# Attention denominators spread over 128 partitions by transfers before one short reciprocal, with the first stage unrolled

**Trace summary.** How to read it: one execution, slowest core, us unless ns; L and a number is a source line. 1 busy time by engine, 2 the same in 40 slices (tenths; PEclk the granted TensorE clock), 3 DMA queues, 4 the chain that set the end, 5 groups by cost and what they waited for, 6 DMA issues and landing times.

```text
span 547.1 us, 9692 instructions
## 1 busy us (share of the span) xinstructions
PE 485.5 (89%) x3314; PEld 370.0 (68%) x3314; DVE 395.0 (72%) x704; ACT 329.1 (60%) x503; POOL 185.6 (34%) x193
## 2 busy tenths in 40 slices
PE   4789999999999998885059999999999999999993
PEld 3343454445454454353058999999999999999993
DVE  3753958798889878676657677876877778777861
ACT  1546666566756554341067687776767777687760
POOL 6950242445443535134401322322132232322311
PEclk9889999999999999586559999999999999999998
DMA  6732011030301011111296677667757775676400
GB/s 172 228 115 77 20 42 55 27 111 21 115 36 51 19 60 39 40 39 48 96 338 224 220 277 234 224 207 251 254 189 230 255 252 193 209 271 232 139 21 19
DMA packets 56330, 77.25 MB, mean 141 GB/s; under 512 B 9162, under 2 KB 47179, under 8 KB 56288
## 3 DMA queue, kind: packets, MB, share of 16 engines
q1 hardware_dynamic: 52272, 65.51, 37.0%
q0 software_dynamic: 4016, 11.20, 5.8%
HBM read 65.50 MB, written 11.77 MB: 141 GB/s over the span
## 4 chain that ended last, share of the span: by engine, by line
PE 42%; DMA 2%; DVE 2%; ACT 2%; issue 1%; SPq 1%; POOL 0%; POOLq 0%
PE O L1426 19%; PE S L1413 15%; PE T L1413 8%; DMA g<-bins 2%; DVE h_l L1351 1%; PE X L1399 1%; ACT h_h L1311 1%; ACT h_f L1307 1%; DVE w_l L1333 0%; POOL out L1276 0%; DVE xe L1346 0%; SPq L1250 0%; SPq L297 0%; SPq L298 0%; DVE o L1365 0%
## 5 line engine op out<-in xcount | busy, mean ns | idle before, releaser
L1276 POOL DMA_INDIRECT out<-o,o_idx x39 | 65.1, 1670 | 208.9 <-DVE o L1365 166.3
L1426 PE MATMUL O<-w_h,h_h 128*128 128x256 f32 x312 | 91.7, 294 | 1.0 <-DVE h_l L1351 0.5
L1426 PE MATMUL O<-w_h,h_l 128*128 128x256 f32 x312 | 88.2, 283 | 0.0
L1426 PE MATMUL O<-w_l,h_h 128*128 128x256 f32 x312 | 88.1, 283 | 0.0
L1413 PE MATMUL S<-xeT_h,w_h 128*128 128x256 f32 (+1 forms) x240 | 67.8, 283 | 2.1 <-DVE xeT_l L1356 2.1
L1413 PE MATMUL S<-xeT_l,w_h 128*128 128x256 f32 (+1 forms) x240 | 68.1, 284 | 0.0
L1413 PE MATMUL S<-xeT_h,w_l 128*128 128x256 f32 (+1 forms) x240 | 68.0, 283 | 0.0
L1351 DVE TENSOR_TENSOR h_l<-h_f,h_h 128x512 fp32r<-128x512 f32 x78 | 51.9, 688 | 20.9 <-ACT h_h L1311 20.9
L1338 DVE TENSOR_TENSOR w_l<-w_raw,w_h 128x2048 fp32r<-128x2048 f32 x23 | 52.7, 2289 | 14.2 <-ACT w_h L1298 14.2
L1426 PEld LDWEIGHTS O<-w_h,h_h 128*128 128x128 f32 x312 | 59.5, 191 | 3.4 <-DVE h_l L1351 2.7
L1426 PEld LDWEIGHTS O<-w_l,h_h 128*128 128x128 f32 x312 | 59.7, 191 | 0.0
(11 more groups left out here) (184 smaller groups left out, 1112.6 us busy)
## 6 DMA issues: line engine op xcount, KB each, us to landing
w_raw<-W SPq DMA_DIRECT2D x46, 1024.0 KB, 6.7
g<-bins SPq DMA_DIRECT2D x16, 260.0 KB, 3.0
xt<-x SPq DMA_DIRECT2D x8, 512.0 KB, 4.6
pay<-x SPq DMA_DIRECT2D x8, 512.0 KB, 3.5
bins<-padding POOLq DMA_DIRECT2D x2, 1170.0 KB, 7.7
mi<-mask SPq DMA_DIRECT2D x8, 128.0 KB, 4.5
miT<-maskT SPq DMA_DIRECT2D x8, 128.0 KB, 2.7
g<-bins SPq DMA_DIRECT2D x7, 130.0 KB, 2.1
```

What stands on the lines that cost most here:

```text
L1276: pool.indirect_dma_start(out=out_rows, out_offset=bass.IndirectOffsetOnAxis(ap=o_idx[b.h][:, t:t + 1], axis=0), in_=o_sb[b.h][:, t, :], i ...
L1426: mm = pe.matmul(O[t][:, 0:H], hh[b.h][:, f, z], ww[b.h][:, f, :], start=(f == 0 and n == 0), stop=(f == FC - 1 and n == 2))
```

**Old kernel.**

| what | value |
|---|---|
| median of 3 runs | 550.32 us (544.03 to 550.5) |
| profiled execution | 548.83 us, span 547.1 us, granted clock 0.936 |
| TensorE matmuls busy | 485.5 us (89%) |
| VectorE busy | 395.0 us (72%) |
| ScalarE busy | 329.1 us (60%) |
| GpSimd busy | 185.6 us (34%) |
| `RECIPROCAL rden<-den`, 128x512, x16 | 53.5 us, 3344 ns each |
| `TENSOR_TENSOR ctxn<-cn,rden` (12 of 16) | 11.1 us, 927 ns each |
| second stage, 280 to 547 us | TensorE busy 256.35 of 267 us |

**Computes.**

```python
x = x + tanh(g_xattn) * attn(layernorm(x), ctx, mask)      # 16 heads, softmax over 64 keys, out projection Wo
# softmax: p = exp(scores - max); ctx = (p @ v) / sum(p)
x = x + tanh(g_ffn) * moe(layernorm(x))                    # route = sigmoid(x @ Wr + br), argmax expert
# expert: gelu(x @ W1[e]) @ W2[e], times the largest route value
```

**Modification.** Per block, the 16 distinct rows of sums (in 8 partitions x 1024) are now copied by a transfer into a tile `den_c` of 128x64. VectorE takes one reciprocal of it. A transfer writes the result to a buffer in memory, `sums_d`, and another reads it back with each row repeated on 16 partitions into `rden`, 128x1024. Both halves of a block are then multiplied together, later in the block's life: `context` needs all of the block's sums. `cn` is doubled. The projection runs in one pass, and it moves behind `values(b, 2)` (and, at the end of the pipeline, behind `values(b, 3)`) in TensorE's order. VectorE does `maxes(a, 0)` and `maxes(a, 1)` ahead of the context, and `maxes(a, 2)` behind `norm2_stats`. SyncE issues the three new transfers behind the load of the rows, and the key mask behind them. The loop is unrolled, so that every count in a wait is a constant.

```diff
-def run_blocks(eng, step):
-
-
-
-    step(Blk(0, 0), None, None, None, None)
-    step(Blk(0, 1), Blk(0, 0), None, None, None)
-    step(Blk(1, 0), Blk(0, 1), Blk(0, 0), None, None)
-    step(Blk(1, 1), Blk(1, 0), Blk(0, 1), Blk(0, 0), None)
-    with eng.Fori(0, B - 2) as i:
-        step(Blk(i + 2, 0), Blk(i + 1, 1), Blk(i + 1, 0), Blk(i, 1), Blk(i, 0))
-        step(Blk(i + 2, 1), Blk(i + 2, 0), Blk(i + 1, 1), Blk(i + 1, 0), Blk(i, 1))
-    step(None, Blk(B - 1, 1), Blk(B - 1, 0), Blk(B - 2, 1), Blk(B - 2, 0))
-    step(None, None, Blk(B - 1, 1), Blk(B - 1, 0), Blk(B - 2, 1))
-    step(None, None, None, Blk(B - 1, 1), Blk(B - 1, 0))
-    step(None, None, None, None, Blk(B - 1, 1))
+
+
+def run_blocks(step):
+
+    blocks = [Blk(k) for k in range(NBLK)]
+    for k in range(NBLK + 4):
+        step(*(blocks[i] if 0 <= i < NBLK else None for i in (k, k - 1, k - 2, k - 3, k - 4)))
...
+    sums_d = nc.dram_tensor("sums_d", (2, NH // 2, HC * BLK), f32, kind="Internal").ap()
...
-        rden = sb("rden", [P, BLK], f32, A)
-        cn = sb("cn", [P, HC, BLK], f32, A)
+        rden = sb("rden", [P, HC, BLK], f32, A)
+        den_c = sb("den_c", [P, NH * BLK // P], f32, A)
+        rden_c = sb("rden_c", [P, NH * BLK // P], f32, A)
+        cn = [sb(f"cn{i}", [P, HC, BLK], f32, A) for i in range(2)]
...
+                def denominators(c):
+
+                    sp.wait_ge(s["den_ready"], 8 * (c.k + 1))
+                    sp.dma_start(den_c[:], den[0:P:DK, :, :]).then_inc(den_col[c.h], 16)
+                    sp.wait_ge(s["rden_col"], c.k + 1)
+                    sp.dma_start(sums_d[c.h].rearrange("h (q n) -> (h q) n", n=NH * BLK // P), rden_c[:])\
+                      .then_inc(sums_out[c.h], 16)
+                    sp.wait_ge(sums_out[c.h], 16 * (c.m + 1))
+                    wait(sp, s["ctx_done"], HC * c.k)
+                    sp.dma_start(rden[:].rearrange("p c n -> p (c n)"),
+                                 sums_d[c.h].unsqueeze(1).broadcast_to([NH // 2, DK, HC * BLK]))\
+                      .then_inc(rden_in[c.h], 16)
+
                 def step(n, a, b, c, d):
-                    if n is not None and not (isinstance(n.k, int) and n.k == 0):
-                        load(n)
+                    later = n is not None and n.k > 0
+                    if later:
+                        load_x(n)
+                        load_token_mask(n)
                     if c is not None:
                         load_rows(c)
+                        denominators(c)
+                    if later:
+                        load_key_mask(n)
...
-                    if g % 2 == 0:
-                        wait(act, s["ctx_done"], 2 * (b.k - 1) + g // 2 + 1)
+                    if g == 0:
+                        wait(act, den_col[1 - b.h], 16 * (b.m + b.h))
+                        wait(act, s["ctx_done"], HC * (b.k - 1))
                     act.copy(den[v:v + 64, g // 2, :], O[g % 2][r:r + 64, :]).then_inc(s["den_ready"], 1)
-                    act.copy(cn[v:v + 64, g // 2, :], O[g % 2][v:v + 64, :]).then_inc(s["den_ready"], 1)
+                    act.copy(cn[b.h][v:v + 64, g // 2, :], O[g % 2][v:v + 64, :]).then_inc(s["den_ready"], 1)
...
-                cch = Chain(dve, s["chain_ctx"], 1)
-
-                def context(b, c):
-
-                    cch.begin(HC * b.k + c)
-                    dve.wait_ge(s["den_ready"], 8 * b.k + 4 * c + 4)
-                    wait(dve, s["ctx_done"], 2 * b.k + c)
-                    cch.link(dve.reciprocal(rden[:], den[:, c, :]))
+                def reciprocals(b):
+                    dve.wait_ge(den_col[b.h], 16 * (b.m + 1))
+                    wait(dve, sums_out[1 - b.h], 16 * (b.m + b.h))
+                    dve.reciprocal(rden_c[:], den_c[:]).then_inc(s["rden_col"], 1)
+
+                def context(b):
+                    dve.wait_ge(s["den_ready"], 8 * (b.k + 1))
+                    dve.wait_ge(rden_in[b.h], 16 * (b.m + 1))
                     wait(dve, s["wo_done"], T * b.k)
-                    dve.tensor_tensor(ctxn[:, c, :], cn[:, c, :], rden[:], ALU.mult).then_inc(s["ctx_done"], 1)
+                    for c in range(HC):
+                        dve.tensor_tensor(ctxn[:, c, :], cn[b.h][:, c, :], rden[:, c, :], ALU.mult)\
+                           .then_inc(s["ctx_done"], 1)
...
                 def step(n, a, b, c, d):
                     if b is None and c is not None:
 
-                        context(c, 1)
+                        reciprocals(c)
                         first(n, d)
+                        context(c)
                         residual(c)
                         norm2_stats(c)
                         slots_and_q_lo(d, None)
@@ -889,26 +899,26 @@
                     if n is not None or d is not None:
                         first(n, d)
                     if c is not None:
-                        context(c, 1)
+                        reciprocals(c)
                     if a is not None or d is not None:
                         slots_and_q_lo(d, a)
+                    if a is not None:
+                        maxes(a, 0)
+                        maxes(a, 1)
                     if c is not None:
+                        context(c)
                         residual(c)
                         norm2_stats(c)
                     if a is not None:
-                        maxes(a, 0)
+                        maxes(a, 2)
                     if c is not None:
                         mean2(c)
                     if a is not None:
-                        maxes(a, 1)
-                        maxes(a, 2)
                         maxes(a, 3)
-                    if b is not None:
-                        context(b, 0)
...
-                        if t == 0:
+                        if t == 2:
...
                 def project(b):
-                    pe.wait_ge(s["ctx_done"], 2 * b.k + 1)
-
-                    k = min(b.k + 2, NBLK) if isinstance(b.k, int) else b.k + 2
-                    pe.wait_ge(s["max_done"], HC * T * k)
-                    pe.wait_ge(s["mx_ready"], k)
-
-                    for c in range(HC):
-                        if c == 1:
-                            pe.wait_ge(s["ctx_done"], 2 * b.k + 2)
-                        for t in range(T):
+                    pe.wait_ge(s["ctx_done"], 2 * b.k + 2)
+
+                    last = b.k + 2 >= NBLK
+                    pe.wait_ge(s["max_done"], HC * T * NBLK if last else HC * T * (b.k + 2) + 2 * HC)
+                    pe.wait_ge(s["mx_ready"], NBLK if last else b.k + 2)
+
+                    for t in range(T):
+                        for c in range(HC):
                             mm = pe.matmul(SC[t // 2][:, (t % 2) * H:(t % 2 + 1) * H], ctxn[:, c, t * P:(t + 1) * P], wo[:, c, :],
                                            start=(c == 0 and t % 2 == 0), stop=(c == 1 and t % 2 == 1),
                                            skip_group_check=True)
-                            if c == 1:
-                                mm.then_inc(s["wo_done"], 1)
+                        mm.then_inc(s["wo_done"], 1)
...
                         key_scores(b, 2)
+                    if a is not None:
+                        token_scores(a, 0)
+                    if b is not None:
+                        values(b, 1)
+                        key_scores(b, 3)
+                    if a is not None:
+                        token_scores(a, 1)
+                    if b is not None:
+                        values(b, 2)
+                    if b is not None and a is None:
+                        values(b, 3)
                     if c is not None:
                         project(c)
                     if d is not None and b is None and c is not None:
                         ranks(d)
-                    if b is not None:
-                        values(b, 1)
-                    if a is not None:
-                        token_scores(a, 0)
-                    if b is not None:
-                        key_scores(b, 3)
-                    if a is not None:
-                        token_scores(a, 1)
-                    if b is not None:
-                        values(b, 2)
+                    if a is not None:
+                        token_scores(a, 2)
                     if c is not None:
                         turn_x1(c)
                     if a is not None:
-                        token_scores(a, 2)
-                    if b is not None and a is None:
-                        values(b, 3)
+                        token_scores(a, 3)
                     if c is not None:
                         logits(c)
-                    if a is not None:
-                        token_scores(a, 3)
```

More of the change, by code:

```diff
@@ L39, with __init__, wait @@
 class Blk:
[L42 to L50, removed]
+    def __init__(self, k):
+        self.k, self.m, self.h = k, k // 2, k % 2
+def wait(eng, sem, value):
+    if value > 0:
         eng.wait_ge(sem, value)
```

(143 more changed lines are left out.)

13 lines of the change are left out of this document (6 added, 7 removed).

**Estimate beforehand.** TensorE was taken to bound the middle of the first stage. At most 4 us won in the steady part against about 16 us lost at the pipeline's end made +12 us: 562 us, range 546 to 575.

**Effect.** New time over old: 1.0965, so slower.

The changed kernel takes 601.23 us (median of four runs, 597.62 to 604.95) against 549.46 us for the kernel before, measured beside it. The ratio is 1.0965, with a 95% interval of 1.0863 to 1.1066: slower by 9.6%. The prediction was 562 us, with a range that ended at 575. Medians are of all executions of a kernel, ratios of its fast ones alone.

A forecast was written before the change was run, and what follows sets the result against it.

The forecast's parts named there:

- TensorE bounds the steady part: Middle of the first stage: TensorE, busy 28.94 of 30 us, wins back only idle time, at most 4 us over about 120.
- the three transfers fit behind the later projection: Steady steps: the new chain of transfers fits behind the later projection with little to spare; no stall counted.
- The way back: Last block's read of the reciprocals from memory into `rden`, 512 KB: 3.5 us.
- the other terms: Last block's chain before the read back: sums in 2.7 us, reciprocal about 0.4, result out 2.7.
- The new order: Steady steps: the prediction entered no cost for the changed sequence of work on TensorE and VectorE.
- the steady part stays at the full clock: Middle of the first stage: TensorE seen busy 28.94 of 30 us at the full clock; no slower clock was entered.
- The end of the pipeline: Last blocks: nothing hides the chain, the last row load slips to about 252 us, projection ends near 269.5: about +16 us.
- The way to the other side: Steady steps: VectorE's long reciprocals delay TensorE, so each shrinks 2 to 3 us; kernel about 546 us; no separate chance given.

**Why the prediction was wrong.**

**The main cause.** The change takes work from VectorE, an engine with room, and puts two things on the path of TensorE, the engine that bounds the stage: a chain of three transfers ahead of the projection, and an order of work in which TensorE waits several times a step. Its projection matmuls waited 34.0 us for the divided context (`ctxn`) where they had waited 1.4. Of the 34.0, 19.4 stand before the last block's projection and 14.6 before the other seven. With the transfers left out and a constant for the denominators, these waits still came to 10.9 us in the new order.

By medians: with that constant, the kernel took 546.98 us in the old order and 568.97 in the new one, so the new order costs about 22 us. The real chain of three transfers adds 32 us (601.23), of which 17 vanish when it is issued ahead of the row load (583.96). The other 15 remain. The 568.97 is a single execution, and a kernel that differs from it only in the place of the context spread from 555.61 us (granted clock 0.957) to 570.85 (0.925), so the line between the two shares can lie several us off. That both are real is safe: ten executions of the constant in the old order ended at 547.67 us or below, all five with the constant in the new order lie between 555.61 and 570.85, and no execution with the chain as changed took less than 597.62. The kernel before, run beside them, took 546.33 to 549.46 us (medians).

**That TensorE bounds the steady part, so that two reciprocals less per block win at most 4 us: right**, and even that could not be measured. With the long reciprocals replaced by a constant in the old order the kernel took 0.9968 of the time before (0.9931 to 1.0005), and with the loop unrolled alone 0.9962 (0.9924 to 1.0001).

**That the three transfers fit behind the later projection, with no stall: this is the step that failed.** Per steady step the kernel lost 6.4 us (residuals of block 0 and 5 at 72.86 and 237.96 us, against 71.28 and 204.23), 32.1 us over five steps where -4 was forecast for the whole part. Three terms were missed:

- The way back was priced as a row load of the same 512 KB, 3.5 us. It took 6.7 us from its issue to the product that waits for it when nothing else was in flight, and 7.8 with a mask and x behind it. For the last block the other terms were 3.5 us in (2.7 forecast), 0.6 for the reciprocal (0.4) and 1.5 out (2.7). The whole chain took 12.2 us there and 13.3 in a steady step, not 9.3.
- The chain was timed from the moment at which the sums are ready. In fact SyncE issues the row load first, which waits for the scatter of two blocks earlier: in one steady step the sums were copied out by 115.7 us and their transfer was issued at 117.77, behind the row load at 117.36. The scatter waits for a norm, the norm for a projection, and the projection now for the chain. The prediction used this link for the last block and did not ask for it in the steady steps, where it closes a loop from one step to the next. In six of the eight blocks the transfer of the sums was issued right behind the row load. Swapping the two in SyncE's order brought the kernel from 601.23 to 583.96 us, and took 12.5 of the 16.1 us that the chain had added to these five steps (165.1 us with the chain, 152.6 after the swap, 149.0 with the constant).
- The new order was taken as free. With the constant in place of the chain a step still took 29.8 us on average against 26.6 before: 28.4 to 29.2 at the full clock, and 34.0 in one step at a granted clock of 0.85. With the same constant in the old order it took 25.8. The last two tiles of token scores, their maxima, and the turned maxima now follow the projection closely, and TensorE waits in turn for the residual (0.41 us), a maximum (0.85) and the row of maxima (1.24), besides 1.12 for `ctxn`.

**That the steady part stays at the full clock: the forecast took this for granted, and it was wrong.** Over four steps TensorE's windows read, after and before (window, length, busy us and instructions of PE, PEld, DVE, ACT, POOL, granted clock, DMA share, GB/s):

```profile
121.15:255.99 134.84, 113.91 (x572) 56.71 (x572) 60.11 (x180) 62.84 (x125) 47.18 (x49) 0.87 0.23 62
```

```profile
95.14:200.96 105.82, 100.80 (x581) 50.85 (x581) 87.89 (x193) 67.58 (x136) 51.09 (x54) 1.00 0.17 57
```

Of 7.3 us more per step, 4.0 are idle time and 3.3 are more busy time for the same work (28.5 against 25.2 us), at a mean granted clock of 0.87 instead of 1.00. A mean of 0.87 is a mixture of the two levels, 2.4 and 1.2 GHz: in one step the same eight query matmuls took 6.20 us after gaps, against 3.70 us in the step before. So over these steps each microsecond of waiting went with nearly another of slower matmuls. The Trainium skill says in "Perfetto Trace Analysis", section "Matmul Optimizations", that TensorE scales its power with its use and that matmuls should therefore run back to back. The trace agrees: the granted clock was 0.87 in the steps with 5.2 us of gaps each, and 1.00 in those with 1.3.

**The end of the pipeline, +16 us: right in mechanism and near in size.** From the residual of block 5 to that of block 7 the kernel took 62.6 us, against 48.5 before: 14.1 us more. The load of the last rows did wait for the scatter that waits for the late projection, and the transfers stood behind it (row load 282.39, sums 283.21, `ctxn` 295.42). Two terms missed in opposite directions, so part of the agreement is luck: the chain took 12.2 us where 9.3 was forecast, and the last 16 projection matmuls took 5.59 us where 6.1 to 7.6 was forecast from matmuls that had run at granted clocks of 0.60 and 0.50. At the full clock the 16 take 3.72 us.

**The way to the other side, that VectorE's reciprocals delay TensorE more than the trace shows: fell.** Taking 9.9 us of VectorE's work out of every 60 left TensorE's busy time where it was (58.44 and 58.58 us), and a step shrank from 26.2 to 25.8 us, not by 2 to 3. Nor do these figures give the 546 us that were put to this way: 2 to 3 us in each of five steps are 10 to 15, less than the 16 of the longer end.

One run could not be used as meant: with the transfers replaced by a single reciprocal of 1024 columns the kernel took 1.0933 of the time before. The 6.5 us instruction held up the slot computation behind it, for which TensorE then waited 13.5 us. So it can't say what the chain costs. It shows that a single long instruction in that place costs about as much as the three transfers did.

**What to carry to other kernels.**

Before taking work off an engine, look for who waits for it: here VectorE was 84% busy in the steady part and the bounding engine hardly waited, so the whole gain on offer was TensorE's 1 us of idle time in 30. Price a detour by transfers from its first issue to its last landing, and follow each wait that stands ahead of it in the same queue around the pipeline: if it leads back to the detour's own consumer, the delay is paid in every step. When a consumer is moved later to make room for a detour, time the move alone, with a constant in the detour's place; here it cost about 22 us by itself.

**What the runs showed of the hardware.**

- The 512 KB read back with each row repeated on 16 partitions took 6.7 us from its issue to the product that used it; a row load of 512 KB landed in 3.7 (median of 8). Windows of the changed kernel, the read back with nothing else in flight, and part of the row load:

```profile
291.50:293.50 2.00, 0.00 (x0) 0.00 (x0) 0.00 (x0) 0.00 (x0) 0.00 (x0) 0.50 0.47 117
```

```profile
284.20:285.00 0.80, 0.00 (x0) 0.00 (x0) 0.00 (x0) 0.00 (x0) 0.00 (x0) 0.50 1.08 385
```

  117 GB/s at a DMA share of 0.47, against 385 GB/s at a share that the view gives as 1.08, a full one. The read back's outermost dimension is 8 (head rows). The Trainium skill, "DMA: Bandwidth & Descriptors", section "Why a DMA increments its semaphore by 16 and not by 1", says that a transfer uses the largest number of engines, up to 16, that divides the outermost dimensions of both its sides. By that rule the read back would use 8. The share of 0.47 agrees. A read back split so that 16 is outermost was not tried.
- The reciprocal on 128 partitions took 0.34 us for 32 columns, 0.55 for 64, 3.34 for 512 and 6.54 for 1024. It goes with the columns: 128 distinct rows of 64 took a sixth of the time of 512 columns in which each row stood 16 times.
- 32 KB to memory landed in 1.5 us (median of 8), and 32 KB from 8 partitions to 128 let the reciprocal start 3.5 us after the issue began (last block).
